# Statistics and factors of the last but one batch set between the last two products of probabilities and values

### What is the reference?

```python
# one feed-forward half, x of shape (S=16, B=256, H=128)
ln1 = _ln(x, ln1_weight, ln1_bias)
q, k, v = split(ln1 @ qkv_weight.T)             # 16 heads of 8, keys and values shared by pairs
attn = softmax(where(causal, scores, NEG))       # over the 16 sequences, for each token position
hidden_after_attn = x + attn_out @ proj_weight.T
y = _ln(hidden_after_attn, ln2_weight, ln2_bias)
top_p, top_i = top_k(softmax(y @ router_weight), 2)
slot = expert * cap + within                     # place in the expert's queue, in order of tokens
moe = scatter_add(gelu(queue @ w1) @ w2 * top_p)
return hidden_after_attn + moe
```

### Which lines change?

The call of `statistics` and `factors` for batch 3 is put ahead of the product of sequence 15, part 1. Everything else, and the order on every other engine, stays.

```diff
                 pv_product(S - 1, 0)
-                pv_product(S - 1, 1)
                 statistics(BATCHES - 2)
                 factors(BATCHES - 2)
+                pv_product(S - 1, 1)
                 choose(choice_chain, BATCHES - 2)
                 statistics(BATCHES - 1)
                 find_places(choice_chain, BATCHES - 2)
```

### What did one profiled run look like?

The page is one execution under the profiler, slowest core; times in us unless marked ns, Lnnn a source line. Parts: engine busy times, 40 slices in busy tenths (PEclk is TensorE's granted clock), DMA queues, the critical chain, the costliest instruction groups (busy, mean ns, idle before and its releaser), DMA issues. The chain is left out here.

```text
span 1100.3 us, 22037 instructions
## 1 busy us (share of the span) xinstructions
PE 852.8 (78%) x6765; PEld 656.3 (60%) x6765; DVE 799.3 (73%) x2464; ACT 428.2 (39%) x802; POOL 441.4 (40%) x502
## 2 busy tenths in 40 slices
PE   5876656459999956789999999687666644999990
PEld 3444445349999924466666666354444543999990
DVE  6589999625556687788888887568999972555564
ACT  4543432212222255745555556474343221222220
POOL 2000677745554512433333334100057773555451
PEclk9788787679999977889999999797977666999996
DMA  9699011023323142722121110000001102332226
GB/s 199 93 249 253 23 38 54 21 59 92 105 68 80 53 153 72 216 61 61 60 59 51 48 57 24 2 0 1 1 23 38 46 17 54 93 88 73 70 68 229
DMA packets 116882, 83.95 MB, mean 76 GB/s; under 512 B 18286, under 2 KB 106070, under 8 KB 115280
## 3 DMA queue, kind: packets, MB, share of 16 engines
q1 hardware_dynamic: 104736, 66.35, 24.2%
q0 software_dynamic: 9216, 12.40, 3.5%
q10 hardware_dynamic: 2864, 4.40, 1.1%
HBM read 42.74 MB, written 46.73 MB: 81 GB/s over the span
## 5 line engine op out<-in xcount | busy, mean ns | idle before, releaser
L762 POOL DMA_INDIRECT queue<-Z,put_at x128 | 168.6, 1317 | 269.6 <-issue 142.8
L1020 POOL DMA_INDIRECT answers<-prodQ,answer_at x160 | 156.0, 975 | 164.0 <-DVE prodQ L993 117.5
L952 ACT ACTIVATE prodQ<-pair 128x1024 f32<-128x1024 f32 x80 | 81.9, 1023 | 253.0 <-PE pair L914 253.0
L914 PE MATMUL pair<-prodQ 128*128 128x256 f32 x640 | 155.2, 386 | 2.8 <-DVE prodQ L961 2.8
L1193 DVE TENSOR_REDUCE kT<-bank 128x3 f32<-128x384 f32 x256 | 134.9, 552 | 29.5 <-PE bank L1185 21.6
L924 PE MATMUL bank<-prodQ 128*128 128x128 f32 x1280 | 155.7, 275 | 0.0
L924 PEld LDWEIGHTS bank<-prodQ 128*128 128x128 f32 x1280 | 149.2, 192 | 0.1
L961 DVE TENSOR_SCALAR prodQ<-bank,lnp 128x256 f32<-128x256 f32 x80 | 43.5, 544 | 130.2 <-PE bank L903 130.2
L1541 POOL TENSOR_SCALAR_AFFINE_SELECT prodV<-prodV 128x512 f32<-128x512 f32 x128 | 81.5, 637 | 141.0 <-ACT prodV L1666 140.8
L914 PEld LDWEIGHTS pair<-prodQ 128*128 128x128 f32 x640 | 117.7, 194 | 17.3 <-DVE prodQ L961 2.1
L1666 ACT ACTIVATE prodV<-pair 128x768 f32<-128x768 f32 x128 | 103.4, 810 | 56.1 <-PE pair L1568 55.6
(11 more groups left out here) (228 smaller groups left out, 1710.2 us busy)
## 6 DMA issues: line engine op xcount, KB each, us to landing
queue<-blank SPq DMA_DIRECT2D x2, 5280.0 KB, 36.7
prodQ<-queue SPq DMA_DIRECT2D x80, 132.0 KB, 2.5
answers<-blank SPq DMA_DIRECT2D x2, 4096.0 KB, 29.9
prodQ<-in_L_ffn_moe_w_dram SPq DMA_DIRECT2D x32, 256.0 KB, 3.1
prodQ<-q_parts SPq DMA_DIRECT2D x33, 128.0 KB
V<-answers SPq DMA_DIRECT2D x16, 256.0 KB, 6.9
prodQ<-k_parts SPq DMA_DIRECT2D x22, 128.0 KB
answers<-prodQ,answer_at POOLq DMA_INDIRECT x160, 2.2
```

What stands on the lines that cost most here:

```text
L762: pool.indirect_dma_start(queue, bass.IndirectOffsetOnAxis(ap=put_at[:, j, k:k + 1], axis=0), Z2[:, j, :], None, bounds_check=E * CAP - 1, ...
L914: ins = pe.matmul(st_ps[b][:, :, :].rearrange("p a c -> p (a c)")[:, f * CH:(f + 1) * CH], w1s[u][:, f * P:(f + 1) * P], xeT[b], start=Tru ...
L952: act.activation(hidden[q % 2].rearrange("p a b -> p (a b)"), st_ps[q % 2][:, :, :].rearrange("p a c -> p (a c)"), ACT.Gelu).then_inc(h_re ...
L1020: pool.indirect_dma_start(answers, bass.IndirectOffsetOnAxis(ap=answer_at[q % NCH][:, a:a + 1], axis=0), ye[q % 2][:, a * D:(a + 1) * D], ...
```

### How long did it take before?

| what | before |
|---|---|
| measured time, median of 3 runs | 1100.94 us (1099.69 to 1101.25) |
| the profiled execution | 1102.07 us, span 1100.3 us |
| PE busy | 852.8 us (78%) |
| DVE busy | 799.3 us (73%) |
| ACT busy | 428.2 us (39%) |
| POOL busy | 441.4 us (40%) |
| mean granted clock of TensorE | 0.871 |

### Faster or slower?

The kernel now needs 0.62% more time.

The kernel after takes 1107.74 us (median of five runs, 1106.09 to 1108.92); the kernel before, beside it, 1100.94 us (1099.69 to 1101.7). The ratio is 1.0062 with a 95% interval of 1.005 to 1.0075: 6.8 us slower.

A forecast was written before the change was run, and what follows sets the result against it. The prediction took each half's end to be bound by the chain from VectorE's last product through TensorE and ScalarE to GpSimd's scatters of batch 3. Delays of 2 x 2.6 = 5.2 us on 1101 us gave 1106.2 us, range 1103.2 to 1109.5.

The forecast's parts named there:

- VectorE gains nothing: End of each half: VectorE's two products of sequence 15 stand end to end, so batch 3's choice starts at the same moment.
- TensorE waits for the second product: Sums of sequence 15: the second half would start at about 891.7 instead of 888.95, so TensorE waits 2.7 us.
- The wait passes through ScalarE: ScalarE works in order: copy of sequence 15, normalising, then rows of batch 3, at about 897.7 rather than 895.13, 2.6 us late.
- Batch 4 is not hit: Batch 4's places move from 903.7 to about 906.3, still ahead of GpSimd, which gets there eight scatters of 1.28 us later.
- The size of the sum: Both halves together: the first scatter of batch 3 comes 2.6 us later in each, 2 x 2.6 = 5.2 us.
- The step that was off: Last step: the first half has the same tail as the second, so the loss is 2 x 2.6 = 5.2 us.
- the likeliest case: Whole kernel: 1106.2 us, from a 2.6 us delay in each half; slower had chance 0.89.
- a lower clock behind the wait: TensorE after its new wait: a lower granted clock would add some 1.5 us a half, outside the 5.2 us sum.
- The case named as the strongest for no loss: Behind the scatters: experts' first loads and TensorE's warm-up absorb 2.6 us a half, time stays 1101 us; within 0.2% had chance 0.07.

### Why the kernel became slower, and where the prediction was off

The main cause: the moved block (statistics and factors of batch 3) puts off the last product by more than TensorE can bridge, and the routing of batch 3 stands behind that product's results on engines that work in order. With the block still between the products, but batch 3's normalising, exponential, rank, rows and places taken out from behind the work of sequence 15 (copies and projection) and of batch 4, the kernel took 1101.53 us, ratio 1.0007 (0.9996 to 1.0018) to the kernel before, where the change as made has 1.0062. By the first scatters of the two halves, 4.1 us of the loss are the delay itself and 3.0 us the lower clock of TensorE behind its wait.

- **VectorE gains nothing.** The prediction said that the two products stand end to end, so that no idle time is filled and the choice of batch 3 starts no earlier. Right: the choice starts 8.03 us behind the start of the first part's product and did so after 8.18 us before.
- **TensorE waits for the second product.** Forecast 2.7 us, measured 2.56 us in the first half and 2.45 us in the second. Before, the second product was ready 1.0 us (0.8 us in the first half) before TensorE had summed the first; that is the slack. With the statistics alone (0.9 us) put between the products it was just about enough, and the kernel took 1100.37 us, beside 1099.93 us of the kernel before.
- **The wait passes through ScalarE.** Right: in the chain that ended last the rows of batch 3 followed the batch's own choice and rank before, and follow the normalising behind the copy of sequence 15 after. ScalarE works in program order, and so the work of an older batch, whose inputs had long been there (its factors were done at 892.0, its normalising began at 899.7), was late because of a newer sequence. In the kernel with the normalising put ahead of the copies of sequence 15, it began at 889.15, right behind its factors, which were done at 889.12. The Trainium skill, page "TensorE: Matmul & The Clock Gate", section "Architectural detail: the array is 16× 32×32, not 1× 128×128", calls the queues of ScalarE and VectorE "strict FIFO"; these rows of ScalarE agree.
- **Batch 4 is not hit.** Right: its places came 3.7 us before GpSimd reached that batch (909.66 and 913.4), so only the first scatter of batch 3 set the time of all sixteen.
- **The size of the sum was off in both terms.** The step that was off is the last one: the likeliest case was summed as pure delay, 2 x 2.6 = 5.2 us, and a lower clock behind the wait was left out of it, as something that would add some 1.5 us a half. The delay alone is smaller: with 18 transposes of no use put into the wait, which kept the granted clock at 1.00, the first scatter came 2.1 us later than before in the first half and 2.0 us in the second, and the kernel took 3.84 us more than before by the medians (1.3 to 4.4 us by the interval of the ratio). The prediction had the rows 2.1 us behind the start of the normalising (1.64 us of normalising that ends near 897.25, and the rows at 897.7); in that run they started 1.63 us behind it. The clock is the rest: without the filling the 16 transposes behind the wait ran at a granted clock of 0.53 and 0.56 and took 3.60 and 3.36 us instead of 1.97 us, and the first scatter came another 1.6 and 1.4 us later. Together 2.1 + 2.0 + 1.6 + 1.4 = 7.1 us, beside 6.8 us measured. The predicted 1106.2 us lay 1.5 us below the measured 1107.74 us, inside its range, but in part by luck: a delay taken 0.5 to 0.6 us a half too large made up for some of the clock term that was left out.
- **Nothing is given back behind the scatters.** The case named as the strongest for no loss, that the experts' loads and warm-up absorb the delay, did not come: the first load of the experts in the second half started at 924.59 instead of 918.34 us, 6.3 us later, and the span grew by 6.9 us.

### What carries over to other kernels?

Before independent work is put ahead of an instruction that another engine waits for, read how long that engine is still busy with what it has: up to this slack (here 1.0 us, where 0.9 us cost nothing that could be measured) the insertion is free, beyond it the other engine waits, and its clock may fall as well. Then follow the late result through every engine that works in order, and ask which older work stands behind it; moving that work ahead can be worth as much as taking the insertion back. If the engine that receives the result is TensorE, count the wait and the transposes behind it at the lower clock as two terms of the sum.

### What did the runs show of the hardware?

A wait of 2.4 to 2.6 us was followed by TensorE's lower clock level. In the kernel after it had worked for about 3 us at a granted clock of 1.00 (projection and 16 transposes, 888.88 to 891.82), idled 2.43 us, and the next 16 transposes ran at 0.56, that is, mostly at 1.2 GHz instead of 2.4; the projection behind them was back at 1.00. With transposes of no use in the wait, so that only 0.7 us of idle time was left, the clock stayed at 1.00 and the sum took 1.97 us. How long a wait must be for the fall was not measured: in the kernel before, the short matmuls behind a wait of 1.94 us ran at 1.00 and those behind one of 2.14 us at 0.72. The Trainium skill, page "TensorE: Matmul & The Clock Gate", section "What's actually happening", has it that "the default state is throttled, and activity releases the throttle"; the run with the wait filled agrees, since activity alone, without any useful work, was worth about 3 us of the time by the medians (6.80 - 3.84), and 1.6 and 1.4 us by the first scatters of the two halves.
